# The two seams of cross-attention put in another order: decoder layer on one core

### Which function is being tuned?

```python
x = layernorm(x + self_attn(x))        # causal, one head of 512, LN inside; out @ o_proj + residual
x = layernorm(x + cross_attn(x, ctx))  # 16 heads of 32 over 375 context rows, mask, clipped scores
# cross_attn: softmax(q k^T / sqrt(32)) v, @ Wo.T + bo, times rs (clipped to 0.3), then LN, gamma, beta
x = layernorm(x + ffn(x))
# ffn: qx, sx = quant_per_tensor(x)  -> needs max|x| over ALL tokens before the first product
#      gelu((qx @ qw1.T) * sx*sw1 + b1), quantised per tensor again, @ qw2.T * s + b2
```

### What does the change do?

Self-attention: the last group's probability products come ahead of the queries of the group before; the last group's queries start on the high part of x1 and wait for the low part only before the third pass. The first context is loaded and split there (high on ScalarE, low on VectorE) in the space of `xn`, which with `qraw` and one `q` buffer now outlives the block. Waits for the stores leave the end of the block. The weights wo are loaded and split in batch 0 of cross-attention. Cross-attention: four small loads come first, three later. In the last batch the tails of batch 30 come after the last `attended` pieces, the sums of chunks 2 and 3 are taken on PE straight from the probabilities, and `output` is done in two halves. Feed-forward: the float32 identity comes first, the first rounding and copies are shared by VectorE and ScalarE, and waits for stores of x2 stand where they are read.

```diff
 # self_attention, sync
+                    if last(g):
+                        sp.wait_ge(xw_lo, 2)
+                        sp.dma_start(wraw[:, :, 0:TP], ctxT[0]).then_inc(ctx_in, 16)
                     sp.wait_ge(q_ok, 4 * g)
                     sp.dma_start(q_v[g - 1], q_b[1 - par]).then_inc(q_out, 16)
...
-            sp.wait_ge(xw_lo, 2)
-            sp.dma_start(wraw[:, :, 0:TP], ctxT[0]).then_inc(ctx_in, 16)
-            sp.wait_ge(xw_lo, 3)
-            sp.dma_start(raw[0][:], xw[2]).then_inc(xw_in[2], 16)
...
-            sp.wait_ge(x1_out, 16 * NG)
-            sp.wait_ge(q_out, 16 * (NG + 1))
-            sp.wait_ge(ctx_in, 16)
 # scalar, after the copy of pT
+                if last(g):
+                    act.wait_ge(ctx_in, 16)
+                    act.wait_ge(z_done, 4 * NG)
+                    nc.scalar.copy(xn[0][:, :, 0:TP], wraw[:, :, 0:TP]).then_inc(chi_ok, 1)
 # vector, end
-            dve.wait_ge(q_done, 4 * NG)
-            cross_weights(2, raw[0], wQ)
+            dve.wait_ge(chi_ok, 1)
+            nc.vector.tensor_tensor(xn[1][:, :, 0:TP], wraw[:, :, 0:TP], xn[0][:, :, 0:TP].bitcast(F32), ALU.subtract)
 # tensor
+            def product_late(out, lhs, rhs, done, late):
+                for k, (l, r) in enumerate(((0, 0), (1, 0), (0, 1))):
+                    if r == 1 and late:
+                        pe.wait_ge(*late)
+                    for c in range(C):
+                        mm = nc.tensor.matmul(out, lhs(l, c), rhs(r, c), start=c == 0 and k == 0, stop=c == C - 1 and k == 2)
+                mm.then_inc(done, 1)
...
-                        pe.wait_ge(x1lo_ok, 4 * g + 4)
+                        pe.wait_ge(x1hi_ok if last(g) else x1lo_ok, 4 * g + 4)
...
-                if not first(g):
+                if not first(g) and not last(g):
                     queries(g - 1)
                 pe.wait_ge(pt_ok, g + 1)
...
                     nc.tensor.matmul(bO[j % 2][0:S, 0:D], pT[:, j, :], z[:, j, :], start=True, stop=True).then_inc(o_done, 1)
+                if last(g):
+                    queries(g - 1)
 # cross_attention, sync
-            for t, src in ((bkt, bk), (bvt, bv), (bot, row(bo)), (gam, row(ln_gamma)), (bet, row(ln_beta)),
-                           (rsc, row(rscale)), (mask, maskT)):
-                sp.dma_start(t[:], src).then_inc(small_in, 16)
-            sp.wait_ge(clo_ok, 1)
-            sp.dma_start(craw, ctxT[1]).then_inc(c_in, 16)
+            for t, src in ((bkt, bk), (mask, maskT), (bvt, bv), (rsc, row(rscale))):
+                sp.dma_start(t[:], src).then_inc(bk_in, 16)
             queries(0, 0)
+            sp.dma_start(craw, ctxT[1]).then_inc(c_in, 16)
+            for t, src in ((bot, row(bo)), (gam, row(ln_gamma)), (bet, row(ln_beta))):
+                sp.dma_start(t[:], src).then_inc(small_in, 16)
+            sp.wait_ge(x1_out, 16 * NG)
+            sp.dma_start(wraw_o[:], xwo).then_inc(wo_in, 16)
+            sp.wait_ge(q_out, 16 * (NG + 1))
...
-            sp.dma_start(x2_first[:], x2_d[0:GB].rearrange("b s d -> s b d")).then_inc(first_in, 16)
             sp.wait_ge(amax_ok, B)
             sp.dma_start(x2_d[B - 1], x1[1][:]).then_inc(x2_out[1], 16)
-            for k in range(2):
-                sp.wait_ge(x2_out[k], 8 * B)
 # scalar and vector
-            split_high(0, 0)
-            split_low(0, 0)
+            def output_weights(c):
+                dve.wait_ge(wo_in, 16)
+                nc.vector.tensor_copy(w["o"][0][:, c, :], wraw_o[:, c, :]).then_inc(wo_ok, 1)
+                dve.wait_ge(wo_ok, 2 * c + 1)
+                nc.vector.tensor_tensor(w["o"][1][:, c, :], wraw_o[:, c, :], w["o"][0][:, c, :].bitcast(F32), ALU.subtract).then_inc(wo_ok, 1)
...
-                    if h == 3 and not first(b):
+                    if h == 3 and not first(b) and not last(b):
                         tail2(b - 1, 1 - par)
...
+                    if first(b) and h % 2:
+                        output_weights(h - 1)
+                        output_weights(h)
...
             attended(B - 1, C - 2)
             attended(B - 1, C - 1)
-            tail1(B - 1)
+            tail2(B - 2, 0)
+            tail1(B - 1, mv1, st1)
+            tail3(B - 2, 0)
             tail2(B - 1, 1)
             tail3(B - 1, 1)
 # tensor
+                if last(b) and h >= 2:
+                    for t in range(TC):
+                        for j in range(NJ):
+                            mm = nc.tensor.matmul(bank[j * HD:(j + 1) * HD, S:2 * S], ones[0:TW, :], pr[h][:, j, t * S:(t + 1) * S],
+                                                  start=t == 0, stop=t == TC - 1)
+                    mm.then_inc(sum_done, 1)
+                    return
...
-            for i in range(2, C):
-                attend(B - 1, 1, i)
-                sums(B - 1, i)
-            output(B - 1)
+            attend(B - 1, 1, C - 2)
+            sums(B - 1, C - 2)
+            output(B - 1, range(0, 2))
+            attend(B - 1, 1, C - 1)
+            sums(B - 1, C - 1)
+            output(B - 1, range(2, C))
 # ffn, scalar
-            act.wait_ge(const_ok, 6)
+            act.wait_ge(const_ok, 3)
+            act.wait_ge(xs_ok, 2)
+            for j in range(2, GB):
+                nc.scalar.activation(xt[0][:, j, :], xt[0][:, j, :], ACT.Identity, bias=magic[0:S, 0:1], scale=xm[0:S, 3:4]).then_inc(xra_ok, 1)
+            for j in range(2, GB):
+                act.wait_ge(xra_ok, j - 1)
+                nc.scalar.activation(xq[:, j, :], xt[0][:, j, :], ACT.Identity, bias=minus[0:S, 0:1]).then_inc(xq_ok, 1)
+            for c in range(2, C):
+                act.wait_ge(xt_done, c + 1)
+                nc.scalar.copy(xqT[0][:, c, :], turn[c][:, 0:GT]).then_inc(xqT_ok, 1)
```

More of the change, by code:

```diff
@@ L42 @@
 PASSES = ((0, 0), (0, 1), (1, 0))
+LEFT = {}
 def wait(eng, sem, value):
@@ L90, in self_attention @@
 def self_attention(nc, x, wqT, wkT, wvT, wo, gamma, beta, xwq, xbq, w1, w2, xw, ctxT, xhat, wraw, wA, wZ, wQ, w1q, w2q, sw1, sw2, x1_d, q_d):
+    stays = ExitStack()
+    s = Names(nc, stays, "left")
+    xn = [s.sb(f"xn{i}", [P, C, GT], F32R) for i in range(2)]
+    qraw, q1 = s.sb("qraw", [P, C, D]), s.sb("q1", [P, GB, C, S])
+    x1_out, q_out = s.sem("x1_out"), s.sem("q_out")
+    LEFT.update(stays=stays, cx=[t[:, :, 0:TP] for t in xn], wo=(qraw, xw[2]), x1_out=x1_out, q_out=q_out)
     with ExitStack() as ctx:
@@ L100, in self_attention @@
         raw = [n.sb(f"raw{i}", [P, C, D]) for i in range(4)]
-        qraw = n.sb("qraw", [P, C, D])
         wint = n.sb("wint", [P, C * D], BF16)
@@ L108, in self_attention @@
         xnT = n.sb("xnT", [P, C, GT])
-        xn = [n.sb(f"xn{i}", [P, C, GT], F32R) for i in range(2)]
         gT = n.sb("gT", [P, C, GT])
         x1T = [n.sb(f"x1T{i}", [P, C, GT], F32R) for i in range(2)]
-        q = [n.sb(f"q{p}", [P, GB, C, S]) for p in range(2)]
+        q = [n.sb("q0", [P, GB, C, S]), q1]
         sc = n.sb("sc", [S, GB, S])
@@ L135, in self_attention @@
         rs2_ok, rh_ok, pt_done, pt_ok, o_done, res_ok = n.sem("rs2_ok"), n.sem("rh_ok"), n.sem("pt_done"), n.sem("pt_ok"), n.sem("o_done"), n.sem("res_ok")
-        stat1, ve1_ok, rstd1_ok, x1_ok, x1_out = n.sem("stat1"), n.sem("ve1_ok"), n.sem("rstd1_ok"), n.sem("x1_ok"), n.sem("x1_out")
+        stat1, ve1_ok, rstd1_ok, x1_ok = n.sem("stat1"), n.sem("ve1_ok"), n.sem("rstd1_ok"), n.sem("x1_ok")
         tx1_done, x1hi_ok, x1lo_ok = n.sem("tx1_done"), n.sem("x1hi_ok"), n.sem("x1lo_ok")
-        q_done, q_ok, q_out = n.sem("q_done"), n.sem("q_ok"), n.sem("q_out")
+        q_done, q_ok = n.sem("q_done"), n.sem("q_ok")
         agg_go = n.sem("agg_go")
         u_in, u_step, u_round, u_int = n.sem("u_in"), n.sem("u_step"), n.sem("u_round"), n.sem("u_int")
-        u_turn, u_ok, xw_in, xw_hi, xw_lo = n.sem("u_turn"), n.sem("u_ok"), [n.sem(f"xw_in{i}") for i in range(3)], n.sem("xw_hi"), n.sem("xw_lo")
-        ctx_in = n.sem("ctx_in")
+        u_turn, u_ok, xw_in, xw_hi, xw_lo = n.sem("u_turn"), n.sem("u_ok"), [n.sem(f"xw_in{i}") for i in range(2)], n.sem("xw_hi"), n.sem("xw_lo")
+        ctx_in, chi_ok = n.sem("ctx_in"), n.sem("chi_ok")
         block = ctx.enter_context(nc.Block())
@@ L498, in queries @@
                         pe.wait_ge(z_ok, 4 * g + 7 + c)
-                    product(bM[c % 2][:, 0:GT], lambda l, k: wQ[l][:, k, c * P:(c + 1) * P],
-                            lambda r, k: x1T[r][:, k, :], q_done)
+                    if last(g):
+                        product_late(bM[c % 2][:, 0:GT], lambda l, k: wQ[l][:, k, c * P:(c + 1) * P],
+                                     lambda r, k: x1T[r][:, k, :], q_done, (x1lo_ok, 4 * g + 4) if c == 0 else None)
+                    else:
+                        product(bM[c % 2][:, 0:GT], lambda l, k: wQ[l][:, k, c * P:(c + 1) * P],
+                                lambda r, k: x1T[r][:, k, :], q_done)
             def unit(g, par, f):
@@ L592, in cross_attention @@
```

(132 more changed lines are left out.)

### What does the profiler show before the change?

One profiled execution on the slowest core, in us unless ns is written; L12 is line 12 of the kernel. 1 busy time (PEld: TensorE's weight loads), 2 busy tenths in 40 slices (PEclk: granted clock), 3 DMA queues, 4 the chain that ended last, 5 costly groups with the idle time before them and its releaser, 6 DMA issues. The chain is left out here.

```text
span 1539.4 us, 33524 instructions
## 1 busy us (share of the span) xinstructions
PE 1449.4 (94%) x13290; PEld 1128.2 (73%) x13290; DVE 1058.9 (69%) x2039; ACT 640.3 (42%) x828; POOL 567.1 (37%) x487
## 2 busy tenths in 40 slices
PE   7999999997799999999999999999999985998786
PEld 3688888885688888888888888888888873554332
DVE  2766656554267777778777777877777775775788
ACT  1333333332343333434333343333334322888752
POOL 0000000000144555455455545545554553651453
PEclk9999999998899999999999999999999996999998
DMA  6023322321511212121121212112121103287953
GB/s 211 28 76 100 99 99 99 100 103 44 151 36 46 71 44 70 44 69 38 44 70 44 70 44 69 38 45 69 44 70 44 51 14 95 68 287 269 341 189 109
DMA packets 80405, 138.58 MB, mean 90 GB/s; under 512 B 4882, under 2 KB 52498, under 8 KB 78562
## 3 DMA queue, kind: packets, MB, share of 16 engines
q1 hardware_dynamic: 80354, 137.87, 27.6%
HBM read 93.82 MB, written 44.04 MB: 90 GB/s over the span
## 5 line engine op out<-in xcount | busy, mean ns | idle before, releaser
L867 PE MATMUL xa_bKV<-xa_cx,wA 128*128 128x376 f32 x1536 | 298.6, 343 | 0.0
L878 PE MATMUL xa_bKV<-wZ,xa_cx 128*125 128x512 f32 x1152 | 284.4, 396 | 7.4 <-DVE xa_cx L766 7.4
L867 PEld LDWEIGHTS xa_bKV<-xa_cx,wA 128*128 128x128 f32 x1536 | 258.4, 188 | 17.9 <-issue 10.8
L878 PEld LDWEIGHTS xa_bKV<-wZ,xa_cx 128*125 128x125 f32 x1152 | 213.6, 187 | 51.9 <-issue 7.8
L702 POOL TENSOR_TENSOR xa_psum<-xa_pr 125x448 f32<-125x448 f32 x128 | 156.0, 1219 | 242.2 <-DVE xa_pr L842 242.2
L842 DVE TENSOR_SCALAR xa_pr<-xa_pr,xa_keep 125x448 f32<-125x448 f32 x384 | 150.7, 449 | 116.2 <-ACT xa_pr L748 114.5
L748 ACT ACTIVATE xa_pr<-xa_bSC 125x1344 f32<-125x1344 f32 x128 | 165.7, 1294 | 138.3 <-PE xa_bSC L929 126.8
L705 POOL TENSOR_TENSOR xa_psum<-xa_psum,xa_pr 125x448 f32<-125x448 f32 x128 | 147.8, 1155 | 12.3 <-POOL xa_psum L702 4.4
L729 ACT ACTIVATE xa_kf<-xa_bKV,xa_bk 128x376 f32<-128x376 f32 x128 | 73.7, 576 | 184.6 <-PE xa_bKV L867 184.6
L735 ACT COPY xa_v<-xa_bKV 125x512 f32<-125x512 f32 x96 | 56.2, 585 | 207.5 <-PE xa_bKV L878 207.5
L929 PEld LDWEIGHTS xa_bSC<-xa_qf,xa_kf 32*125 32x125 f32 x3072 | 95.2, 183 | 48.8 <-issue 46.8
(11 more groups left out here) (170 smaller groups left out, 2191.9 us busy)
## 6 DMA issues: line engine op xcount, KB each, us to landing
wraw<-in_ctxT SPq DMA_DIRECT2D x32, 752.0 KB, 5.0
ff_hr<-h_scratch SPq DMA_DIRECT2D x7, 2048.0 KB, 11.1
wraw<-in_w SPq DMA_DIRECT2D x8, 1024.0 KB, 7.4
sa_raw<-in_x SPq DMA_DIRECT2D x8, 896.0 KB, 5.9
x_scratch<-sa_qraw SPq DMA_DIRECT2D x8, 896.0 KB, 5.0
xa_qf<-q_scratch SPq DMA_DIRECT2D x32, 224.0 KB, 4.9
xa_x<-x_scratch SPq DMA_DIRECT2D x32, 224.0 KB, 4.8
x_scratch<-xa_x SPq DMA_DIRECT2D x32, 224.0 KB, 2.3
```

Of the source, the lines that this page charges most:

```text
L867: mm = nc.tensor.matmul(bKV[0][:, 0:TP], w["k"][l][:, c, m * P:(m + 1) * P], cx[par][r][:, c, :], start=c == 0 and k == 0, stop=c == C - 1 ...
L878: mm = nc.tensor.matmul(bKV[1][0:TW, 0:D], cx[par][l][:, c, t * TW:(t + 1) * TW], w["v"][r][:, c, :], start=c == 0 and k == 0, stop=c == C ...
```

### How fast was the old version?

| | |
|---|---|
| time, median of 3 | 1541.69 us (1541.52 to 1543.24) |
| profiled execution | 1541.35 us, span 1539.4 us, granted clock 0.976 |
| PE, share of the span | 94% (1449.4 us) |
| DVE / ACT / POOL | 69% / 42% / 37% |

### Did it help?

New time over old: 0.9828, so faster.

The changed kernel takes 1514.78 us (median of 5 runs, 1514.4 to 1519.36) against 1542.41 us (5 runs) before: ratio 0.9828, 95% interval 0.9811 to 0.9845. The profiled execution took 1514.78 us, its span is 1513.0 us, the granted clock 0.987 instead of 0.976, PE busy 95%.

The account below looks back on a forecast made before the run. TensorE, busy 94% of the span, was taken to bind inside every stage. Gains of 16 us and 9.6 us at two seams made 25.6, taken as 24.5: 1541.7 - 24.5 = 1517.2 us, range 1512 to 1523.

Parts of the forecast that it names:

- The first seam: Second-last self-attention group's queries to cross-attention's first values: 44.2 us becomes 29.8, plus 2.5 from the clock, less 1: gain 16.
- the second: End of cross-attention into the feed-forward: earlier output product, no wait for the last store, earlier identity, shared rounding; gain 9.6 us.
- The x1 chain hides under 10 us of queries: Self-attention's last groups: the chain, about 10 us after the products start, hides under 10.05 us of queries.
- Stores not waited for, context already split, and 2.5 us from the clock kept: Start of cross-attention: no wait for q's store or context split; first values at full clock, 5.46 to 2.95 us.
- The output product ends 8 us earlier, the postponed tails give 2.1 back: End of cross-attention: product ends about 1270.5 instead of 1278.55; two postponed tail pieces cost 2.1 us on VectorE after it.
- wo's split moves into batch 0, where VectorE has room: Start of cross-attention: the output weights' split leaves the seam for the first batch; no size of its own given.
- Stalls in batch 0 cost 1 us: First batch of cross-attention: 1 us taken off the first seam's gain for stalls, leaving 16.
- The steady loops are left alone: Steady loops of the stages: claimed untouched, the change acting only at two seams; no gain or loss counted.
- Rounding and copies shared with ScalarE give 1 us, the identity 0.5: Start of the feed-forward: sharing this work with ScalarE gives 1 us, making the identity earlier 0.5 us.
- Chains seldom close up completely, so 1.1 us less: Both seams together: the summed gain of 25.6 us is taken as only 24.5.
- The strongest way to the other side: Cross-attention's first batches: moved loads and wo's split starve PE, which waits and drops its clock, some 30 us: 1546; slower 0.015.

### Why was the prediction right, and which terms were off?

The forecast was 1517.2 us (1512 to 1523); measured were 1514.78 us. The main cause is the one it named: PE lost its waits at the two seams of cross-attention. The first seam, up to the first scores, became 17.66 us shorter in the trace (forecast 17, less 1 for stalls behind it), the second 9.69 us (forecast 9.6).

- *The x1 chain hides under 10 us of queries.* Right, and the largest single term. The chain is the residual, statistics and normalisation that turn the last probability products into x1. With only the order of the last group put back in the changed kernel PE idled 6.23 us again, its transposes and queries ran partly at half clock, and the first values came 9.09 us later. (The median rose by 12.1 us to 1526.9; the trace is of a run of 1523.6 us, and the rest is in no trace.)
- *Stores not waited for, context already split, and 2.5 us from the clock kept.* Right. With the waits for stores put back alone PE idled 4.29 instead of 1.70 us and its first values took 5.46 instead of 3.06 us; with the feed-forward's later start this cost 6.9 us. With the context's split alone put back the gap was 4.89 us and the values 5.38 us: 5.5 us. These two sums overlap, as each contains the same 2.3 to 2.4 us of clock. The Trainium skill, "TensorE: Matmul & The Clock Gate", section "Why this matters for your kernels", says that long idle gaps between bursts of matmuls send TensorE back to its half clock; the trace agrees, with 1.00 granted behind the gap of 1.70 us and 0.52 behind the one of 4.29 us. "DMA: Bandwidth & Descriptors", section "Latency and other measured facts", of the Trainium skill puts most of a transfer's fixed time, about 2 us, into the round trip to the memory; the last store of x2 in the kernel before took 2.3 us from issue to landing, and not waiting for it saved 1.92 us.
- *The output product ends 8 us earlier, the postponed tails give 2.1 back.* Right: 8.8 us and 1.6 us, counted from the last scores. With that end put back alone 6.98 us were lost.
- *wo's split moves into batch 0, where VectorE has room.* Not put back alone, nor were the new order of the small loads and the early start of the last queries. In the kernel before the split of wo ended 3.6 us after the last queries (398.04 against 394.44 us), so that the gain from the stores needed it out of the way too; this is argued, not run. The parts that were put back account for 17.3 of the 17.66 us at the first seam (9.09, 2.59 and 3.19 us, and 2.4 us of clock counted once) and 8.9 of the 9.69 us at the second.
- *Stalls in batch 0 cost 1 us.* About right: 0.76 us (23.94 instead of 23.18 us from its first scores to those of batch 1). While VectorE splits wo, its subtraction took 1.50 instead of 0.69 us, GpSimd's addition beside it 1.47 instead of 1.15 us, and PE waited 0.47 us for that sum.
- *The steady loops are left alone.* Wrong, and the step that missed, in both directions. The stretch of cross-attention grew by 2.16 us; besides the 0.76 us of batch 0, some 1.4 us of it are a steady 0.09 us for each pair of batches (53.92 against 53.83 us, 15.5 pairs). Even batches now read their context from self-attention's buffer in rows of 448 elements. With the rows packed to 376 the even batch took 26.94 instead of 26.98 us, against 26.91 before; why it isn't wholly back stays open. Self-attention ahead of the seam became 2.27 us shorter instead: 0.85 us of it is steady, 0.14 us a group, in every profiled kernel with the new self-attention, the rest lies before the second group. And the feed-forward from its first layer on took 1.06 us more: its clock came back later (6.3 to 8.2 us after PE's restart in six kernels with the new start, 3.9 and 4.1 us in two with the old). The cause of both stays open.
- *Rounding and copies shared with ScalarE give 1 us, the identity 0.5.* Only 0.53 us came in all. ScalarE needed 0.76 us for each of its two roundings, VectorE 0.44, so ScalarE's half ended at 1266.32, 2.74 us after it began, where VectorE alone had needed 3.0 for all four; of the copies nothing was won.
- *Chains seldom close up completely, so 1.1 us less.* They closed: the two seams gave 27.35 us in the traces, where the prediction had 26.6 before the stalls. The medians differ by 27.6 us, the two traces by 26.4. That the unforeseen terms outside the seams (2.27 us gained ahead of them, 1.4 and 1.06 us lost behind the first and the second) nearly cancel is luck.

The strongest way to the other side, starved queries and bias in the first batches and 1546 us, did not come: the one wait for loads there (ScalarE and VectorE until 388.50) left no wait on PE.

### What carries over to other kernels?

At a seam between two stages list everything that ends last within a few microseconds (a chain, a weight split, a store's landing, an operand's split) and move them together: the new order alone, applied to the kernel before, brought 6 us instead of the 9 that it was worth once the others were gone. Price a gap with the slower clock behind it, but count that price once. And a buffer that outlives its stage keeps that stage's row width, in every trip of the next loop.

### What did the runs show of the hardware?

- The clock did not fall after PE's gaps of 1.70 us; it was at its lower level (1.2 GHz) behind gaps of 4.29, 4.39, 4.89, 7.42 and 8.60 us.
- Behind two short gaps in a row, 1.01 and 0.62 us with four transposes between them, it fell in three of the six profiled executions that have the new order and not in the other three: the same eight products took 5.4 to 5.5 us or 4.06. The window view of the kernel with the context's rows packed:

```profile
356.00:358.00 2.00, 0.93 (x9) 0.56 (x8) 0.00 (x0) 1.09 (x3) 0.00 (x0) 1.00 0.00 0
358.00:364.00 6.00, 5.44 (x9) 2.06 (x10) 2.70 (x5) 1.85 (x2) 0.00 (x0) 0.72 0.00 0
```

  The columns are the stretch, its length, busy time (and number of instructions) of PE, PEld, DVE, ACT and POOL, the granted clock, and DMA share and GB/s; the clock is 0.72 there and 1.00 in the changed kernel's own trace. This may be part of why the changed kernel's five runs lie between 1514.4 and 1519.4 us; no trace of the slower ones exists.
- After the long gap at the feed-forward the granted clock came back to 2.4 GHz 4.1 us after PE's restart in the kernel before and 3.9 us in the kernel before with the new order alone, but 6.5 us in the changed one and 6.3 to 8.2 us in its five variants, though the work there is nearly alike. Why is open; it doesn't explain the whole spread of the last stretch, as the longest return (8.2 us) went with 243.87 us and the longest stretch (245.38 us) with a return of 6.4 us.
- The same products took slightly other times in kernels where the buffer they read lay elsewhere or in wider rows: 86.0 to 86.2 against 86.7 us for 384 products of self-attention, and 26.98 against 26.94 us for an even batch of cross-attention with rows of 448 and of 376 elements.
